# Splitting a layer's projection weights part by part, in four slots that all layers share

### What does this kernel compute?

```python
def attn_layer(x, Wqkv, qs, ksc, Wo):
    qkv = x @ Wqkv                       # Wqkv[i]: 128 x 3072, queries, keys, values
    q, k, v = jnp.split(qkv, 3, -1)
    ...
    q = l2norm(q) * qs                   # then rotary tables
    k = l2norm(k) * ksc
    ...
    out = local_attention(q, k, v)       # softmax over 64 keys for each window of 32
    return out @ Wo

for i in range(6):
    x = attn_layer(shift_tokens(x), Wqkv[i], q_scale[i], k_scale[i], Wo[i]) + x
    x = ffn_layer(shift_tokens(x), ...) + x
```

### What does the change do?

The halves get four slots of one part each (16 KB a partition each in place of 12 KB), and `stage` shrinks from three parts to one. Part p of layer L lies in slot (3L + p) mod 4. Each part has a load of its own, issued when the low half of the part before it is made (the first layer's keys and values land in two other buffers that are still unused). The queries' part of the next layer is split at the end of the step six before the layer's first tile, the keys' and the values' parts three and two before it.

```diff
-        stage = sb("stage", [P, 3 * INNER])
-        wqkv_hi, wqkv_lo = (sb(n, [P, 3 * INNER], F32R) for n in ("wqkv_hi", "wqkv_lo"))
+        SLOTS = 4
+        stage = sb("stage", [P, INNER])
+        wqkv_hi, wqkv_lo = (sb(n, [P, SLOTS, INNER], F32R) for n in ("wqkv_hi", "wqkv_lo"))
...
+        def slot_of(layer, part):
+            return (3 * layer + part) % SLOTS
+
+        def staged(layer, part):
+            if layer == 0 and part:
+                return probs_t[:].rearrange("p c t -> p (c t)") if part == 1 else scores[:].rearrange("p c a k -> p (c a k)")
+            return stage[:]
+
+        def splits_at(k):
+            out = []
+            for part, ahead in ((0, 6), (1, 3), (2, 2)):
+                if k > 0 and is_tile(k + ahead) and (k + ahead) % PER_LAYER == 0:
+                    out.append(((k + ahead) // PER_LAYER, part))
+            return out
...
-                def load_wqkv(layer):
-                    sp.wait_ge(split_lo, 3 * layer)
-                    sp.dma_start(stage[:], w["Wqkv"][layer]).then_inc(wqkv_loaded, 16)
+                def load_wqkv(layer, part):
+                    if layer:
+                        sp.wait_ge(split_lo, 3 * layer + part)
+                    sp.dma_start(staged(layer, part), w["Wqkv"][layer][:, part * INNER:(part + 1) * INNER]).then_inc(wqkv_loaded if layer else first_loaded[part], 16)
...
                     if layer + 1 < LAYERS and at == 0 and k >= 0:
-                        load_wqkv(layer + 1)
+                        load_wqkv(layer + 1, 0)
+                    for split, part in splits_at(k - 1):
+                        if part < 2:
+                            load_wqkv(split, part + 1)
...
                 def split_weights(layer, part):
-                    cols = slice(part * INNER, (part + 1) * INNER)
-                    act.wait_ge(wqkv_loaded, 16 * (layer + 1))
-                    if part < 2:
-                        act.wait_ge(q["qk_projected"], tile("qk_projected", layer * PER_LAYER - 1))
+                    if layer:
+                        act.wait_ge(wqkv_loaded, 16 * (3 * layer - 2 + part))
                     else:
-                        act.wait_ge(q["v_projected"], tile("v_projected", layer * PER_LAYER - 1))
-                    nc.scalar.copy(wqkv_hi[:, cols], stage[:, cols]).then_inc(split_hi, 1)
+                        act.wait_ge(first_loaded[part], 16)
+                    if part:
+                        act.wait_ge(q["qk_projected"], tile("qk_projected", layer * PER_LAYER - 1, part))
+                    elif layer:
+                        act.wait_ge(q["v_projected"], tile("v_projected", (layer - 1) * PER_LAYER - 1))
+                    nc.scalar.copy(wqkv_hi[:, slot_of(layer, part)], staged(layer, part)).then_inc(split_hi, 1)
...
-                    if is_tile(k + 3) and (k + 3) % PER_LAYER == 0 and k > 0:
-                        split_weights((k + 3) // PER_LAYER, 0)
-                        split_weights((k + 3) // PER_LAYER, 1)
-                    if is_tile(k + 2) and (k + 2) % PER_LAYER == 0 and k > 0:
-                        split_weights((k + 2) // PER_LAYER, 2)
+                    for layer, part in splits_at(k):
+                        split_weights(layer, part)
```

More of the change, by code:

```diff
@@ L1222, in body @@
         consts_loaded, wqkv_loaded, wo_loaded, ffn_loaded = (ph.sem(k) for k in ("consts_loaded", "wqkv_loaded", "wo_loaded", "ffn_loaded"))
+        first_loaded = [ph.sem(f"first_loaded{i}") for i in range(3)]
         vals_loaded = [ph.sem(f"vals_loaded{i}") for i in range(2)]
@@ L1323, in window_values @@
                             sp.dma_start(vals[keys:keys + BACK, 1 - p, 0], v_tile[P - BACK:P, odd]).then_inc(vals_loaded[1 - p], 16)
-                load_wqkv(0)
+                for part in range(3):
+                    load_wqkv(0, part)
                 load_wo(0)
@@ L1343, in _, with product @@
                 pe.wait_ge(pads_ready, 2)
[L1345 to L1349, removed]
+                def product(out, hi, lo, slot, d0, d1):
+                    nc.tensor.matmul(out, hi, wqkv_hi[:, slot, d0:d1], start=True, stop=False)
+                    nc.tensor.matmul(out, hi, wqkv_lo[:, slot, d0:d1], start=False, stop=False)
+                    return nc.tensor.matmul(out, lo, wqkv_hi[:, slot, d0:d1], start=False, stop=True)
                 def ys_of(m):
@@ L1391, in project_v @@
                     for i in range(2):
-                        last = product(bank[:, VALUES[i], :], hi, lo, 2 * INNER + i * 512, 2 * INNER + (i + 1) * 512)
+                        last = product(bank[:, VALUES[i], :], hi, lo, slot_of(m // PER_LAYER, 2), i * 512, (i + 1) * 512)
                     last.then_inc(q["v_projected"], 1)
@@ L1408, in project_qk @@
                     for i in range(2):
-                        c0 = a * INNER + i * 512
-                        last = product(bank[:, QK[a][i], :], hi, lo, c0, c0 + 512)
+                        last = product(bank[:, QK[a][i], :], hi, lo, slot_of(m // PER_LAYER, a), i * 512, (i + 1) * 512)
                     last.then_inc(q["qk_projected"], 1)
@@ L1771, in split_weights @@
                 def split_weights(layer, part):
-                    cols = slice(part * INNER, (part + 1) * INNER)
+                    slot = slot_of(layer, part)
                     dve.wait_ge(split_hi, 3 * layer + part + 1)
-                    nc.vector.tensor_tensor(wqkv_lo[:, cols], stage[:, cols], wqkv_hi[:, cols].bitcast(F32), ALU.subtract).then_inc(split_lo, 1)
+                    nc.vector.tensor_tensor(wqkv_lo[:, slot], staged(layer, part), wqkv_hi[:, slot].bitcast(F32), ALU.subtract).then_inc(split_lo, 1)
                 def centre(m):
```

### What did one profiled run look like?

How to read it: one execution, slowest core, us unless ns; L and a number is a source line. 1 busy time by engine, 2 the same in 40 slices (tenths; PEclk the granted TensorE clock), 3 DMA queues, 4 the chain that set the end, 5 groups by cost and what they waited for, 6 DMA issues and landing times. The chain is left out here.

```text
span 4595.0 us, 167423 instructions
## 1 busy us (share of the span) xinstructions
PE 4112.4 (89%) x70858; PEld 3335.7 (73%) x71050; DVE 3218.4 (70%) x5446; ACT 2632.4 (57%) x4318; POOL 2429.1 (53%) x1973
## 2 busy tenths in 40 slices
PE   6886999999999999999999999999998759668767
PEld 6885777777777777777777777777776449558457
DVE  4557777877778777877778777777775564564554
ACT  2324666666665666566666666666665437546445
POOL 3335665666566556656666566655663227517026
PEclk9997999999999999999999999999999869878878
DMA  1003222232222222232222222222221021221122
GB/s 27 0 0 92 68 68 69 58 90 69 69 66 78 69 68 67 61 85 71 67 70 77 71 67 68 70 62 70 68 66 44 10 64 49 72 63 44 28 67 77
DMA packets 214267, 281.83 MB, mean 61 GB/s; under 512 B 58926, under 2 KB 103764, under 8 KB 212788
## 3 DMA queue, kind: packets, MB, share of 16 engines
q1 hardware_dynamic: 199796, 249.82, 20.6%
q0 software_dynamic: 9536, 19.55, 1.6%
q10 hardware_dynamic: 4224, 2.10, 0.2%
HBM read 54.95 MB, written 18.28 MB: 16 GB/s over the span
## 5 line engine op out<-in xcount | busy, mean ns | idle before, releaser
L1717 POOL TENSOR_TENSOR local_normed<-local_rot,local_sines 128x512 f32<-128x512 f32 x768 | 954.8, 1279 | 837.4 <-PE local_bank L1429 832.9
L1727 POOL TENSOR_TENSOR local_normed<-local_normed,local_inv_norm 128x1024 f32<-128x1024 f32 x384 | 734.2, 1934 | 273.8 <-ACT local_inv_norm L1617 273.8
L1794 DVE TENSOR_TENSOR local_rot<-local_bank,local_table 128x1024 f32<-128x1024 f32 x384 | 470.2, 1224 | 399.9 <-ACT local_squares L1598 393.3
L1347 PE MATMUL local_bank<-local_wqkv_hi,local_ys_hi 128*128 128x512 f32 x1152 | 493.5, 428 | 33.9 <-issue 22.0
L1593 ACT COPY local_v_tile<-local_bank 128x1024 f32<-128x1024 f32 x192 | 195.1, 1016 | 545.0 <-PE local_bank L1349 545.0
L1794 DVE TENSOR_TENSOR local_sines<-local_bank,local_table 128x1024 f32<-128x1024 f32 x384 | 466.1, 1214 | 0.0
L1800 DVE TENSOR_REDUCE local_norm<-local_squares 128x16 f32<-128x1024 f32 x384 | 463.8, 1208 | 0.0
L1349 PE MATMUL local_bank<-local_wqkv_hi,local_ys_lo 128*128 128x512 f32 x1152 | 456.8, 397 | 0.0
L1348 PE MATMUL local_bank<-local_wqkv_lo,local_ys_hi 128*128 128x512 f32 x1152 | 454.7, 395 | 0.0
L1598 ACT ACTIVATE local_squares<-local_bank 128x1024 f32<-128x1024 f32 x384 | 397.0, 1034 | 76.9 <-PE local_bank L1349 76.9
L1781 DVE TENSOR_REDUCE local_top<-local_bank 128x16 f32<-128x1024 f32 x192 | 234.8, 1223 | 239.3 <-PE local_bank L1377 238.8
(11 more groups left out here) (406 smaller groups left out, 8821.5 us busy)
## 6 DMA issues: line engine op xcount, KB each, us to landing
local_vals<-local_v_tile SPq DMA_DIRECT2D x1152, 130.0 KB
local_vals<-local_v_tile SPq DMA_DIRECT2D x672, 65.0 KB
local_stage<-in_L_ffn_Wqkv SPq DMA_DIRECT2D x6, 1536.0 KB, 7.7
moe_w<-in_L_ffn_W SPq DMA_DIRECT2D x3, 2048.0 KB, 9.7
x_rows<-moe_rows SPq DMA_DIRECT2D x24, 256.0 KB, 4.6
moe_w<-y_rows SPq DMA_DIRECT2D x24, 256.0 KB, 5.3
local_wo<-in_L_ffn_Wo SPq DMA_DIRECT2D x6, 512.0 KB
moe_taken<-x_rows,moe_take POOLq DMA_INDIRECT x149, 2.6
```

Source lines behind the costliest of these rows:

```text
L1347: nc.tensor.matmul(out, hi, wqkv_hi[:, d0:d1], start=True, stop=False)
L1717: last = nc.gpsimd.tensor_tensor(of_heads(normed, a)[:, :, to], of_heads(rot, a)[:, :, to], of_heads(sines, a)[:, :, of], ALU.add)
L1727: nc.gpsimd.tensor_tensor(of_heads(normed, a), of_heads(normed, a), inv_norm[:, a * HEADS:(a + 1) * HEADS].unsqueeze(2).to_broadcast([P, H ...
L1794: last = nc.vector.tensor_tensor(of_heads(out, a), src, table[:, m % TILES, row, :].unsqueeze(1).to_broadcast([P, HEADS, HD]), ALU.mult)
```

### How fast was the old version?

| what | value |
| --- | --- |
| time, median of 3 (lowest to highest) | 4583.93 us (4583.06 to 4589.22) |
| time of the profiled execution, and its span | 4596.79 us, 4595.0 us |
| mean granted clock of TensorE | 0.948 |
| busy: TensorE, its weight load, VectorE, ScalarE, GpSimd | 89%, 73%, 70%, 57%, 53% |
| granted clock, 866 to 915 us | 1.00 |
| split, high half (ScalarE), 18 times, median | 1.057 us |
| split, low half (VectorE), 18 times, median (shortest) | 2.918 us (1.214) |
| load of a layer's weights, 1536 KB, issue to landing, median | 7.7 us |
| load issued at | 345.2 us (first layer) to 2505.1 us (sixth) |
| window values copied at that layer's end, first to last issue (SyncE) | 879.68 to 885.86 us |
| TensorE busy in 832 to 848 us (mid-layer) | 15.95 of 16 us |
| TensorE busy in 866 to 882 and 882 to 898 us (a layer's end) | 13.00 and 13.20 of 16 us |

### What was predicted before the run?

TensorE sets the pace in mid-layer, VectorE's back-to-back splits hold it at layer ends. Layer-end gain of 12 to 14 us less 0 to 2.5 us for the early split: 4583.9 - 13 + 1 = 4572 us, range 4564 to 4582.

### Faster or slower?

About level: a run takes 0.4% less time than it did.

| what | before | after |
| --- | --- | --- |
| time, median of 12 (lowest to highest) | 4591.33 us (4581.32 to 4599.16) | 4571.44 us (4564.64 to 4578.17) |
| ratio, 95% interval | | 0.996 [0.995, 0.997] |
| time of the profiled execution, and its span | 4596.79 us, 4595.0 us | 4565.46 us, 4563.7 us |
| mean granted clock of TensorE | 0.948 | 0.948 |
| load of the weights, issue to landing, median | 7.7 us for 1536 KB, six times | 3.8 us for 512 KB, 16 times |

The kernel is faster by 0.4%, 14 to 23 us by the interval.

A forecast was written before the change was run, and what follows sets the result against it.

The forecast's parts named there:

- What bounds the layer end: Layer end: VectorE's queue moves up one split, about 2.8 us; gain 2.3 to 2.8 us at each of five.
- The wait by wait account: TensorE at a layer end: loses 2.02 us before the queries' product and 0.30 us before the keys'.
- the waits that I said would stay: TensorE at a layer end: the last wait stays, since all before it moves together.
- its upper bound: Layer ends: VectorE hands on nearly all of 2.8 us at each of five, 14 us in all.
- The price of the early split: Early place: maximum delayed about 1.1 us behind VectorE's 1.75 us wait; cost 0 to 0.5 us each, 0 to 2.5 in all.
- The way to the other side: Values' load lands 7 us late, ScalarE stands: about 4 us lost per layer end, 4604 us; slower by over 0.2%: 0.07.
- The size: Whole kernel: 13 us of gain less 1 of price, from 4583.9 to 4572 us.

The follow-up runs named there:

- the third profile: The changed kernel, unaltered, run again side by side with the kernel before: ratio 0.9957 [0.9944, 0.9969] to the kernel before, phase 3106.5 us.
- the kernel with the values in mid-step: Changed kernel with five slots, keys' split early too, and values' low half made right behind the maximum's subtraction: ratio 0.9923 [0.991, 0.9936] to the kernel before.

### Why was the prediction right, and where it was short?

The main cause: at each of the five layer ends VectorE's queue decided when the next tile's scores were taken up, and the change took one of two weight subtractions out of it. The pair took 5.76 us, the one that is left 2.93 us, and the step between the score maxima of two tiles there fell from 22.7 to 19.9 us, 14 us in five. In two kernels profiled side by side the six-layer phase, from the first to the last of its 192 score maxima, became 15.3 us shorter, 14.5 of them in these five steps.

- **What bounds the layer end: right.** I had put the gain at 2.3 to 2.8 us for each layer end, by VectorE's queue; it is 2.8 to 2.9, at the upper edge. With the queries' split early and the keys' subtraction made twice, the whole gain was gone again (ratio to the kernel before 0.9992 [0.9982, 1.0002]), though TensorE did not wait for the queries at all; it waited 3.13 us for the keys' low half instead. That tells the queue from a mere wait for the queries.
- **The wait by wait account: wrong in one item.** I had TensorE lose both its 2.02 us before the queries' product and its 0.30 us before the keys'. The second stayed (0.31 us): the keys' subtraction and TensorE's arrival both moved up. The sum of the waits shown there thus fell by 2.0 us and not by 2.3. Of the waits that I said would stay, the 1.82 us before the probabilities were 1.81 and the 1.73 us before the values' product 1.72. The forecast held all the same, since its upper bound came from VectorE's queue and not from this list.
- **The price of the early split: right, at the low end.** I had put it at 0 to 0.5 us at each of the five early places. The two tile steps around that place took 161.6 to 162.0 us, summed over the five, in the changed kernel and 161.8 to 162.3 in the kernel before. With that subtraction made twice they took 173.1 us, 2.3 us more each: with one split VectorE is done 0.77 us before ScalarE's exponential starts, so the slack holds one split and little more.
- **The way to the other side: did not occur.** I had feared that the values' part, now loaded only behind the copies of window values, would land 7 us late. It was issued at 882.47 us, behind the last of them, and landed in 3.8 us, at 886.31; ScalarE rounded it at 888.70, and waited for it at none of the five layer ends. The margin is not large: with the scale tables moved away as well, ScalarE waited up to 1.23 us for this load at three of the five.
- **Slots and smaller loads: nothing that shows**, as I had reckoned without saying so. With both kept and the early split undone the kernel took 1.0009 [0.9999, 1.0018] of the time before; with the early split and one load a layer, run twice, 0.9962 and 0.9961, beside 0.9949 to 0.996 for the change.
- **The size: a little short.** The prediction had 12 us (13 of gain less 1). Three measurements of the change gave 0.996, 0.9949 and 0.9957 of the time before, that is 18 to 23 us, each interval 5 or 6 us to either side. The 14 us of the layer ends, which the prediction did name, lie at or beyond the low end of these intervals. That the predicted 4572 us and the measured median of 4571.44 us agree so closely is luck: the gain was under-estimated by 6 us or more, and the kernel before, put at 4583.93 us by three runs, had a median of 4591.33 us over twelve, 7 us higher.

What stays open is the rest of some 5 us. In two profiles of the change the phase took 3090 us, with 11 to 15 us less in the steps away from the layer ends than in the kernel before and in the third profile; the third had 3106.5 us, and the kernel with the early split and one load a layer had 3107.8 and 3105.3 us. That looks like scatter, but its source is not found: TensorE's waits with no releaser came to 51, 51 and 61 us in the three profiles of the change and to only 49 us in the one of 3107.8 us, and the granted clock from 400 to 3500 us was 1.00 in all of them. No run shows that none of it belongs to the change.

### What carries over to other kernels?

Where a pipelined loop changes its weights, find the engine whose queue has no gap there (here VectorE, with 5.76 us of subtraction before the next scores) and count the length of all that stands in it; naming the part that TensorE awaits is not enough, since the wait moves to whatever comes next (3.13 us before the keys' product, when the queries' part was early and the keys' was made twice). Move work to a step where that engine waits anyway, and measure how much fits: here one piece was free and a second cost 2.3 of its 2.9 us. With the keys' split, the scale tables and the values' subtraction moved as well, the kernel came to 0.9903 [0.9888, 0.9919] of the time before. Not every move pays: the values' subtraction took away TensorE's waits of 1.7 us and made 8.2 us of new ones in all, since it stood before products that TensorE needed in the same step.

### What did the runs show of the hardware?

VectorE's subtraction for the low halves, with both inputs in SBUF, waits for the GpSimd instruction in flight. The fourteen traces hold 262 of these subtractions of 128x1024 elements. The 61 that started with no GpSimd instruction running took 1.21 to 1.23 us. Each of the other 201 took 1.08 us more than that GpSimd instruction still had to run: 1.45 us with 0.38 us left, 2.40 us with 1.31 left (888.49 us in the kernel with the values in mid-step), 2.83 us with 1.75 left (823.14 us in the changed kernel, 0.15 us after GpSimd's start), 2.93 us with 1.85 left. That is why one split cost up to 2.93 us at the layer end and not 1.22. The other engine waits too: GpSimd's next instruction took 2.88 us in place of 1.90 when a subtraction stood in front of it, and its little one 1.94 us in place of 1.14 when VectorE had started 0.18 us ahead (878.91 against 879.09 us). VectorE's maximum, which reads PSUM, kept its 1.21 to 1.23 us throughout. Nor does it hold for every instruction: VectorE's products for the scale tables, whose two inputs lie in SBUF too, kept their 0.28 to 0.42 us beside the little GpSimd instruction.

The Trainium skill, page "Advanced Engine Details and Errata", section "Miscellaneous Facts", says that GpSimd shares a read and a write interface with VectorE, and that this conflicts with VectorE instructions that have two SBUF inputs. The trace of the subtraction agrees: 2.83 to 2.93 us against 1.22.

This made one change worth twice its length: with only the scale tables moved away from the layer end, about 1.5 us of VectorE time there, each layer end lost 3.1 us. The keys' subtraction then came before GpSimd's work and not behind it, at all five, and was itself shorter by 1.7 us. The kernel took 0.9927 [0.9915, 0.994] of the time before.
